# ScalarE copies both halves of the attention output, VectorE none

**Profiler page.** One profiled execution on the slowest core, in us unless ns is written; L12 is line 12 of the kernel. 1 busy time (PEld: TensorE's weight loads), 2 busy tenths in 40 slices (PEclk: granted clock), 3 DMA queues, 4 the chain that ended last, 5 costly groups with the idle time before them and its releaser, 6 DMA issues.

```text
span 1561.2 us, 23572 instructions
## 1 busy us (share of the span) xinstructions
PE 1531.1 (98%) x8246; PEld 1271.8 (81%) x8246; DVE 1346.1 (86%) x2617; ACT 1136.7 (73%) x1483; POOL 801.7 (51%) x708
## 2 busy tenths in 40 slices
PE   7999999999999999999999999999999999999996
PEld 6877888888888888888888888888888888888875
DVE  6888998889889898998889988898898989988785
ACT  5676777777777777777767877677777867777663
POOL 3654454646536565454645536565355644545212
PEclk9999999999999999999999999999999999999998
DMA  3111110111010011110111000111100111100000
GB/s 130 60 38 36 39 35 3 39 37 39 35 40 11 28 39 36 41 35 3 39 37 39 35 19 22 37 39 36 41 24 15 39 36 41 35 3 16 17 1 4
DMA packets 21111, 50.79 MB, mean 33 GB/s; under 512 B 4185, under 2 KB 12674, under 8 KB 20610
## 3 DMA queue, kind: packets, MB, share of 16 engines
q1 hardware_dynamic: 20994, 49.29, 9.4%
HBM read 47.98 MB, written 1.17 MB: 31 GB/s over the span
## 4 chain that ended last, share of the span: by engine, by line
PE 93%; DVE 3%; ACT 2%; issue 1%; DMA 0%; POOL 0%; POOLq 0%; ACTq 0%; DVEq 0%
PE score_ps L1382 36%; PE out_ps L1382 34%; PE bank_a L1605 3%; PE bank_b L1458 2%; PE bank_a L1592 2%; PE bank_a L1572 2%; PE bank_b L1572 2%; PE bank_a L1655 2%; PE bank_a L1581 1%; PE bank_b L1581 1%; PE bank_a L1622 1%; PE bank_a L1647 1%; PE bank_b L1647 1%; DVE xt_lo L1003 1%; PE bank_a L1458 1%
## 5 line engine op out<-in xcount | busy, mean ns | idle before, releaser
L908 ACT ACTIVATE expo<-score_ps 128x1024 f32<-128x1024 f32 (+1 forms) x416 | 427.1, 1027 | 278.5 <-PE score_ps L1382 274.9
L984 DVE TENSOR_TENSOR p_lo<-expo,p_hi 128x1024 fp32r<-128x1024 f32 (+1 forms) x416 | 533.6, 1283 | 20.6 <-ACT p_hi L796 20.0
L796 ACT CAST p_hi<-expo 128x1024 fp32r<-128x1024 f32 (+1 forms) x416 | 433.2, 1042 | 16.8 <-PE out_ps L1382 11.5
L303 POOL TENSOR_SCALAR ctx<-ctx,neg_mean,rstd 128x127 f32<-128x127 f32 (+1 forms) x416 | 402.1, 980 | 3.7
L1251 DVE TENSOR_SCALAR expo<-expo 128x1024 f32<-128x1024 f32 (+1 forms) x416 | 324.2, 779 | 55.8 <-ACT expo L908 55.7
L1382 PE MATMUL score_ps<-q_hi,xt_hi 128*128 128x512 f32 x830 | 285.9, 425 | 0.0
L1382 PE MATMUL out_ps<-p_hi,xh_hi 128*128 128x512 f32 (+1 forms) x832 | 261.3, 395 | 3.4 <-DVE xh_lo L1096 1.6
L1382 PE MATMUL score_ps<-q_lo,xt_hi 128*128 128x512 f32 x830 | 259.0, 393 | 0.0
L1382 PE MATMUL score_ps<-q_hi,xt_lo 128*128 128x512 f32 x830 | 257.8, 392 | 0.0
L1382 PE MATMUL out_ps<-p_lo,xh_hi 128*128 128x512 f32 (+1 forms) x832 | 257.5, 390 | 0.0
L1382 PE MATMUL out_ps<-p_hi,xh_lo 128*128 128x512 f32 (+1 forms) x832 | 257.3, 390 | 0.0
(11 more groups left out here) (314 smaller groups left out, 1952.5 us busy)
## 6 DMA issues: line engine op xcount, KB each, us to landing
ctx<-in_ctx SPq DMA_DIRECT2D x32, 768.0 KB
shared<-recip_row SPq DMA_DIRECT2D x30, 512.0 KB, 3.5
kept_sb<-in_kept SPq DMA_DIRECT2D x1, 1412.0 KB, 6.2
shared<-in_project SPq DMA_DIRECT2D x1, 1090.0 KB, 5.1
ctx<-in_ctx SPq DMA_DIRECT2D x32, 32.5 KB
xq<-in_x SPq DMA_DIRECT2D x16, 64.0 KB, 4.9
kept_sb<-in_values SPq DMA_DIRECT2D x1, 1024.0 KB, 9.1
res<-in_x SPq DMA_DIRECT2D x16, 64.0 KB, 4.0
```

Of the source, the lines that this page charges most:

```text
L303: last = nc.gpsimd.tensor_scalar(ctx[b][0:m, t, 1:DIM], ctx[b][0:m, t, 1:DIM], neg_mean[0:m, t:t + 1], rstd[0:m, t:t + 1], ALU.add, ALU.mult)
L796: nc.scalar.copy(p_hi[i % P_BUFFERS][0:m, :], e_buffer(parity, i)[0:m, :]).then_inc(p_hi_ready, 1)
L908: nc.scalar.activation(e_buffer(it.parity, i)[0:m, :], score_ps[i % 2][0:m, :], ACT.Exp).then_inc(exp_ready, 1)
L984: nc.vector.tensor_tensor(p_lo[k][0:m, :], e_buffer(parity, i)[0:m, :], p_hi[k][0:m, :].bitcast(f32), ALU.subtract).then_inc(p_lo_ready, 1)
```

**Starting point.**

| what | value |
|---|---|
| median of three runs | 1564.06 us |
| the profiled execution | 1562.98 us, its span 1561.2 us |
| TensorE busy (PE, matmul) | 1531.1 us, 98% |
| VectorE busy (DVE) | 1346.1 us, 86% |
| ScalarE busy (ACT) | 1136.7 us, 73% |
| GpSimd busy (POOL) | 801.7 us, 51% |
| chain that ended last | PE 93%, DVE 3%, ACT 2% |
| o_t copy, first half, ScalarE (L764) | 32 times, median 587 ns |
| o_t copy, second half, VectorE (L990) | 32 times, median 681 ns |

**Task.**

```python
lat = layernorm(latents, ln_l_w, ln_l_b)                 # 32 x 64 x 128
ctx = layernorm(context, ln_c_w, ln_c_b)                 # 32 x 1601 x 128
q = (lat @ Wq)                                           # 16 heads of 64
k, v = jnp.split(ctx @ Wkv, 2, axis=-1)
attn = jnp.einsum('bhnd,bhsd->bhns', q, k) * D ** -0.5
attn = jax.nn.softmax(jnp.clip(attn, -11.0, 11.0), axis=-1)
out = jnp.einsum('bhns,bhsd->bhnd', attn, v)
x = x + out.transpose(0, 2, 1, 3).reshape(b, n, INNER) @ Wo + bo
```

**Patch.** ScalarE copies columns 0 to 511 of out_ps and right behind it columns 512 to 1023; VectorE's function and its three calls are gone. The two semaphores are renamed and keep their waiters.

```diff
@@ act.evacuate_out
                     nc.scalar.copy(o_t[:, 0:8, b * TOKENS:(b + 1) * TOKENS],
-                                   out_ps[:, 0:512].rearrange("p (h n) -> p h n", h=8)).then_inc(out_taken_act, 1)
+                                   out_ps[:, 0:512].rearrange("p (h n) -> p h n", h=8)).then_inc(out_taken_first, 1)
+                    nc.scalar.copy(o_t[:, 8:16, b * TOKENS:(b + 1) * TOKENS],
+                                   out_ps[:, 512:1024].rearrange("p (h n) -> p h n", h=8)).then_inc(out_taken_rest, 1)
@@ vector
-                def evacuate_out(B, b):
-
-                    dve.wait_ge(pv_done, (B + 1) * TILES)
-                    nc.vector.tensor_copy(o_t[:, 8:16, b * TOKENS:(b + 1) * TOKENS],
-                                          out_ps[:, 512:1024].rearrange("p (h n) -> p h n", h=8)).then_inc(out_taken_dve, 1)
-
@@ vector, iteration
-                        if it.front and i == LAG - 1:
-                            evacuate_out(2 * r + 1, 1)
-                        if it.tiles and i == TILES + LAG - 1:
-                            evacuate_out(2 * p, 0)
@@ vector, tail
-                    evacuate_out(BATCH - 1, 1)
@@ tensor, weigh
-                            pe.wait_ge(out_taken_act, B)
-                            pe.wait_ge(out_taken_dve, B)
+                            pe.wait_ge(out_taken_first, B)
+                            pe.wait_ge(out_taken_rest, B)
@@ tensor, tail
-                    pe.wait_ge(out_taken_act, BATCH)
+                    pe.wait_ge(out_taken_first, BATCH)
                     heads_out(0)
                     heads_out(1)
-                    pe.wait_ge(out_taken_dve, BATCH)
+                    pe.wait_ge(out_taken_rest, BATCH)
```

More of the change, by code:

```diff
@@ L391, in perceiver_kernel @@
         pv_done = sem("pv_done")
-        out_taken_act = sem("out_taken_act")
-        out_taken_dve = sem("out_taken_dve")
+        out_taken_first = sem("out_taken_first")
+        out_taken_rest = sem("out_taken_rest")
         recips_ready = sem("recips_ready")
@@ L578, in reciprocals @@
                 def reciprocals(B, b):
-                    sp.wait_ge(out_taken_act, B + 1)
-                    sp.wait_ge(out_taken_dve, B + 1)
+                    sp.wait_ge(out_taken_first, B + 1)
+                    sp.wait_ge(out_taken_rest, B + 1)
                     sp.dma_start(sums[:, :], o_t[0:1, :, b * TOKENS:(b + 1) * TOKENS]).then_inc(sums_in, 16)
```

**After the run.** The kernel now needs 0.64% more time.

The kernel after takes 1572.99 us (1572.83 to 1573.05, 3 runs) against 1564.06 us (1562.31 to 1564.25): the medians lie 8.93 us apart, and the ratio, taken over the runs and not from the two medians, is 1.0064 with a 95% interval from 1.0051 to 1.0078.

The account below looks back on a forecast made before the run. The prediction took TensorE, busy for 98% of the span, to bound the kernel; 14 delays of 0.59 us made 8.2 us on 1564.06 us, forecast as 1572 us, 8 in 10 between 1568.5 and 1574.5.

Parts of the forecast that it names:

- TensorE bounds the kernel, and only what makes it stand still counts.: Where the change acts: TensorE is busy for 98% of the span, so only what makes it stand still lengthens the run.
- v_diag is delayed by the copy's whole length, 0.59 us, so 14 x 0.59 = 8.2 us.: Step 15, pairs 1 to 14: ScalarE's queue has no gap, so the context transposes start about 0.59 us later, 8.2 us together.
- In step 2, where the second batch ends, the delay costs nothing, as ScalarE soon waits for TensorE again.: After the second batch: no cost, as other products precede the next weighing and ScalarE soon waits 0.39, then 1.64 us.
- The sooner release of out_ps brings nothing.: After the first batch: no gain from freeing out_ps sooner, since the weighing stands behind the transposes in TensorE's order.
- VectorE, freed of 21.8 us, might hand over xt_lo sooner at the hot-expert products.: Strongest way to end not slower: less of a 6.6 us wait, with smaller v_diag push, about 1564 us; within 0.2%: 0.06.

**Why the prediction was right.**

The forecast was 1572 us, 8 us slower, and 1572.99 us was measured. **The main cause is the one it named.** In step 15, where a pair's first batch ends, ScalarE's queue has no gap; the second copy pushes the copies to v_diag back by 0.48 us, and the context transposes, which reuse v_diag's bank, start that much later (2.71 instead of 2.23 us behind the first copy) in each of 14 pairs. With the change made in step 15 alone the kernel took 1569.21 us, 6.35 us over its own before, with TensorE's wait on v_diag at 12.9 instead of 6.1 us. The second cause, which it had put at nothing, is step 2: there the same delay passes through VectorE and comes out as a wait of the transposes on bank_b. Subtracting the matmuls' starts in the two traces gives 6.7 us for the first place and 3.4 us for the second. So two of its steps were off, and that the total came so near is partly luck: 1.5 us too much in one place stands against 3.4 us left out in the other.

- *TensorE bounds the kernel, and only what makes it stand still counts.* Right: its busy time is 1532.8 us after and 1531.1 us before, and the loss is in two waits ahead of its transposes.
- *v_diag is delayed by the copy's whole length, 0.59 us, so 14 x 0.59 = 8.2 us.* The mechanism was right and the size off: 0.48 us a pair, 6.7 us. In this queue the copy takes its length less about 0.10 us from those behind it. The rows of before showed that: the cast began 0.49 us behind the start of a 0.59 us copy.
- *In step 2, where the second batch ends, the delay costs nothing, as ScalarE soon waits for TensorE again.* Wrong. With the change made in step 2 and behind the last batch alone, the kernel took 1567.13 us, 4.27 us more. That ScalarE recovered was true: in both kernels it waits 1.64 us for TensorE ahead of its second cast to xt_hi. But it had first handed xt_hi to VectorE 0.48 us late. VectorE then shows no idle time for the next three steps and makes up only 0.18 us, so its third subtraction to xt_lo is still 0.30 us late, and the last context transpose of step 6 waits for the bank that it frees: 8.8 us in 15 waits in the kernel after, one wait of 1.7 us before. With that subtraction moved ahead of a clip the kernel after came down to 1569.92 us, and in a pair of runs on one chip the same move took 1572.10 down to 1568.49 us. The prediction had looked for slack on the engine that was delayed and not on the one that it feeds.
- *The sooner release of out_ps brings nothing.* Held: the weighing stands behind the transposes in TensorE's queue, and it starts 0.46 us later (3.20 instead of 2.74 us behind the first copy) although out_ps is free sooner (1.08 instead of 2.51 us behind it).
- *VectorE, freed of 21.8 us, might hand over xt_lo sooner at the hot-expert products.* Did not happen: that wait is 6.6 us in 13 times in both kernels. VectorE's busy time did not even fall (1346.1 and 1346.0 us), as others of its instructions grew longer; and in step 2 it now waits 1.09 us for p_hi, its waits for p_hi having grown from 20.0 to 34.7 us in all.

It is not the place ahead of v_diag alone that is dear. With v_diag's copies moved ahead of the cast, the wait on v_diag was gone and the time stayed at 1572.70 us, since p_hi and then p_lo, which had come only 0.05 us ahead of its use before, came late, and the wait of the weighing on p_lo rose from 4.4 to 15.3 us. With the second copy moved behind v_diag, the wait on v_diag was back at 6.1 us and the time stayed at 1572.10 us, since out_ps came free late. In that stretch TensorE wants three results of ScalarE almost at once, v_diag, p_hi by way of p_lo, and the freed out_ps, and in each of the three orders tried the one that was put last made it wait, at about the same price in all. Whether another order is cheaper is left open.

The Trainium skill, "Perfetto Trace Analysis", section "Optimizing Scalar/DVE Operations", says that moving some work to ScalarE may make sense where VectorE is saturated. Over the whole span VectorE was busy 86% and ScalarE 73%, and here the move cost time. Where the copies stand the shares were others: around step 2 (773.6 to 778.0 us) ScalarE was busy for 4.39 of 4.40 us before the change and VectorE for 3.36, and around step 15 (825.7 to 830.0 us) both were full, with 4.16 and 4.30 of 4.30 us.

**What to carry to other kernels.**

Before moving an instruction to a less busy engine, look at the stretch in which it will run: is the queue gapless there, and who waits for the next two or three results of that engine? Follow the delay on through the engines that it feeds, for one that has recovered may have handed it to one that can't; a producer that ends 0.05 us before its consumer starts, as twice here, shows no wait and can still be too late once it is delayed. A reordering should be judged by the time and by the whole list of waits, not by the wait that it removes.

**What the runs showed of the hardware.**

VectorE lost 21.8 us of copies and its busy time did not change (1346.1 and 1346.0 us): its p_lo subtractions together took 542.5 us instead of 533.6 and its clips 331.7 instead of 324.2. GpSimd's busy time fell meanwhile from 801.7 to 717.4 us; its normalisation of the context alone went from a mean of 980 to 843 ns each. Apart from the copies the instructions of both are the same in number and shape, so shape alone does not set their lengths. Nor does the number of VectorE's copies. With the change in step 15 alone the normalisation took a mean of 845 ns, with the change in step 2 alone 980, and with all copies on ScalarE but v_diag's ahead of the cast it took 980 again, GpSimd 783.3 us and VectorE 1330.9. The lengths go with the order of the work around step 15; that the two engines slow each other there is likely and not shown, and which pairs of instructions do was not tried.
